# Fewer key pieces in the context stage, GpSimd work moved, and seven more filler matmuls in a two-layer decoder

**Profile.** One profiled execution on the slowest core, in us unless ns is written; L12 is line 12 of the kernel. 1 busy time (PEld: TensorE's weight loads), 2 busy tenths in 40 slices (PEclk: granted clock), 3 DMA queues, 4 the chain that ended last, 5 costly groups with the idle time before them and its releaser, 6 DMA issues.

```text
span 260.1 us, 5852 instructions; the slowest of 8 cores (254.0 to 260.1 us)
## 1 busy us (share of the span) xinstructions
PE 239.3 (92%) x2274; PEld 171.2 (66%) x2274; DVE 184.0 (71%) x427; ACT 150.1 (58%) x335; POOL 140.0 (54%) x170
## 2 busy tenths in 40 slices
PE   7599999879878999999999999999999999999980
PEld 3334564665656895545744887887887888888640
DVE  2796938992695575698868888768878677766344
ACT  1495817645658754357546758566676685667410
POOL 6054009995459765134322878777776657662111
PEclk9968759999999999999999999999999999999995
DMA  5999900000000000720000124304421441230000
GB/s 139 244 269 360 268 13 3 0 1 3 1 0 3 0 1 4 155 69 3 3 0 3 41 68 107 90 14 98 97 55 54 97 105 39 60 66 0 3 0 20
DMA packets 6377, 16.59 MB, mean 64 GB/s; under 512 B 1126, under 2 KB 2791, under 8 KB 5902
## 3 DMA queue, kind: packets, MB, share of 16 engines
q1 hardware_dynamic: 6350, 16.22, 24.4%
HBM read 8.36 MB, written 0.13 MB: 33 GB/s over the span
## 4 chain that ended last, share of the span: by engine, by line
PE 65%; DVE 21%; ACT 5%; POOL 3%; issue 3%; DMA 2%; SPq 0%; POOLq 0%; DVEq 0%; ACTq 0%
PE ps L563 8%; PE ps L1069 8%; PE ps L1055 5%; PE ps L1054 5%; PE ps L1024 5%; PE ps L1071 4%; DVE xmax L1966 3%; PE ps L1086 2%; DMA early<-in_early 2%; PE ps L650 2%; PE ps L641 2%; PE ps L947 2%; DVE wg_l L1645 2%; ACT home L1400 2%; PE ps L685 2%
## 5 line engine op out<-in xcount | busy, mean ns | idle before, releaser
L1467 POOL TENSOR_TENSOR pr_l<-home 128x512 f16<-128x512 f32 x67 | 64.4, 968 | 37.6 <-ACT home L1400 36.8
L1400 ACT ACTIVATE home<-ps 128x512 f32<-128x512 f32 (+1 forms) x84 | 47.4, 566 | 25.8 <-PE ps L1055 23.7
L1966 DVE TENSOR_REDUCE xmax<-ps 128x1 f32<-128x512 f32 x72 | 47.9, 683 | 9.6 <-PE ps L1024 8.4
L1069 PE MATMUL ps<-c_tok,home 128*128 128x194 f16 (+1 forms) x312 | 49.8, 247 | 0.6 <-DVE pr_l L2027 0.2
L1071 PE MATMUL ps<-c_tok,pr_l 128*128 128x97 f16 (+1 forms) x312 | 46.1, 206 | 0.0
L1054 PE MATMUL ps<-home,wg 128*128 128x256 f16 (+1 forms) x156 | 39.0, 273 | 0.1
L563 PE MATMUL ps<-quiet 128*128 128x512 bf16 x119 | 37.0, 423 | 1.3 <-POOL quiet L1469 1.3
L1069 PEld LDWEIGHTS ps<-c_tok,home 128*128 128x128 bf16 (+1 forms) x312 | 30.3, 97 | 4.5 <-DVE pr_l L2027 1.9
L1071 PEld LDWEIGHTS ps<-c_tok,pr_l 128*128 128x128 f16 (+1 forms) x312 | 30.4, 97 | 1.0
L1055 PE MATMUL ps<-raw_tok,wu 66*128 66x256 f16 (+1 forms) x104 | 26.0, 273 | 0.0
L563 PEld LDWEIGHTS ps<-quiet 128*128 128x128 bf16 x119 | 12.1, 107 | 10.4 <-issue 3.0
(11 more groups left out here) (333 smaller groups left out, 600.1 us busy)
## 6 DMA issues: line engine op xcount, KB each, us to landing
wg<-keys_h SPq DMA_DIRECT2D x6, 200.1 KB, 2.6
wg<-keys_l SPq DMA_DIRECT2D x6, 200.1 KB, 3.6
wg<-in_wg SPq DMA_DIRECT2D x1, 1088.0 KB, 16.4
wu<-in_wu SPq DMA_DIRECT2D x1, 1088.0 KB, 18.3
wd<-in_wd SPq DMA_DIRECT2D x1, 1088.0 KB, 22.5
wu<-keys_h SPq DMA_DIRECT2D x5, 200.1 KB, 3.8
wg<-ct SPq DMA_DIRECT2D x4, 200.1 KB, 3.0
home<-in_pack SPq DMA_DIRECT2D x1, 768.0 KB, 11.6
```

The lines of the kernel that those rows point to most:

```text
L1069: mm(o, xp_high(n, k_, q0, P), c_tok[0:k_, kt, :, :].rearrange("p a c -> p (a c)"), start=(p == 0 and j == 0 and t == 0), stop=False, skip ...
L1400: fn(xp[0:k_, n % 3, 0:w], bank(CROSS_BANK[n % 3], k_, 0, w), ACT.Exp, scale=XD ** -0.5).then_inc(xexp_done, 1)
L1467: sub = lambda to, a, b: g_.tensor_tensor(to, a, b, ALU.subtract)
L1966: red(xmax[:, q // 3, q % 3:q % 3 + 1], bank(b, P, 0, PARTS[q % 3][1]), AX.X, ALU.max).then_inc(xmax_read, 1)
```

**Starting point.**

| | us |
|---|---|
| median of 3 executions (lowest, highest) | 261.94 (261.58, 262.15) |
| the profiled execution | 262.14 |
| span of its slowest core, core 3 | 260.1 |
| TensorE busy in that span | 239.3 (92%) |
| VectorE, ScalarE, GpSimd busy | 184.0, 150.1, 140.0 |
| share of TensorE in the chain that ended last | 65% |
| fillers (L563), 119 of them, busy | 37.0 |

**Task.**

```python
# x: [8, 256, 128]; ctx_768: [8, 1601, 96]; mask: [8, 1601] (all float32 except the mask)
x = ln(x + attn0(x))                     # 16 heads of 8, rotary, causal
x = ln(x + xattn0(x, ctx))               # one head, 1601 keys      <- "context stage"
x = ln(x + experts(x))                   # 32 experts of 64 (8 used) + a shared one
x = ln(x + attn1(x))                     # 16 heads of 8, relative positions, causal
x = ln(x + xattn1(x, ctx, mask))         # 12 heads of 64, 1601 keys, key mask
x = ln(x + ffn(x))                       # 8 experts, softmax gate over 0.3
# in xattn1: k = (ctx @ Wk.T + bk).reshape(b, 1601, 12, 64)   <- the "key pieces"
```

**Change tried.** The context stage makes eight pieces, not ten: none behind pairs 5 and 6 of its seven pairs of key tiles. All later pieces move up by two numbers, so that the second self attention still makes six in the same places, and two more are made ahead of head 0: piece 22 in the place of two fillers, and piece 23 behind the last row maxima of head 0, where fillers go from five to three. GpSimd's sums of biases move from ahead of the context stage to behind the experts. Its parts of pieces 16 to 22 run together ahead of head 0, not one after each of heads 0 to 5; piece 23's runs after head 0. The first self attention gets seven fillers more: three in the wait for the slot copies, four in and around the value products.

```diff
-SIDE_JOBS = [("fold", 0)] + [("keys", j) for j in range(10)] + [job[1:] for job in IN_EXPERTS] + [("keys", j) for j in range(16, 24)] + [("fold", 3), ("fold", 4)]
+SIDE_JOBS = [("fold", 0)] + [("keys", j) for j in range(8)] + [job[1:] for job in IN_EXPERTS] + [("keys", j) for j in range(14, 23)] + [("fold", 3), ("keys", 23), ("fold", 4)]
-            return stage[j % 2] if j < 18 else kept[j - 18]
+            return stage[j % 2] if j < 16 else kept[(j - 16) % 7]
...
# TensorE
                 if pair[0] == 0:
+                    if i == 0:
+                        warm(3, SIDE)
                     pe.wait_ge(slot_act.sem, slot_act.at(i, 2))
...
-            FILL = (2, 0, 1, 0, 2), (1, 0, 3, 1, 4)
+            FILL = (2, 0, 2, 1, 2), (1, 0, 3, 1, 4)
...
                 values(i, 2)
+                if i == 0:
+                    warm(1, 3)
                 values(i, 3)
...
                 values(i, 4)
+                if i == 0:
+                    warm(1, 3)
                 values(i, 5)
...
                     project_first(0)
-                    warm(2, 7)
+                    keys(22)
                     for q in range(3):
...
                     if p >= 2:
                         context_values(p - 2)
-                    if p:
+                    if 0 < p < NPAIR - 2:
                         keys(p + 1)
                 context_values(NPAIR - 2)
-                keys(NPAIR + 1)
+                keys(NPAIR - 1)
                 context_values(NPAIR - 1)
...
-                keys(NPAIR + 2)
+                keys(NPAIR)
...
             def experts():
+                pe.wait_ge(pack2_in, 32)
...
                     max_part(0, q)
+                keys(23)
                 pe.wait_ge(xmax_read, 3)
+                warm(3, MISC)
                 fold(4)
-                warm(5, MISC)
                 max_row(0)
...
# ScalarE follows the same order; in its keys(j):
-                if 2 <= j <= 18:
+                if 2 <= j <= 16:
                     act.wait_ge(keys_made, j - 1)
+                if j == 23:
+                    act.wait_ge(keys_made, 17)
...
# GpSimd: from ahead of tokens_low() and the context stage to behind the experts
             pool.wait_ge(pack2_in, 32)
             ... five sums part(1) to part(5), the copy part(0), bias_k ...
...
+            for j in range(16, 23):
+                keys(j)
             for n in LOW_ON_POOL:
                 ...
-                if n % NPAIR == NPAIR - 1 and n // NPAIR < 6:
-                    keys(18 + n // NPAIR)
+                if n == NPAIR - 1:
+                    keys(23)
```

More of the change, by code:

```diff
@@ L74 @@
 SIDE = 2
-IN_EXPERTS = sorted([(c, "keys", 10 + k) for k, c in enumerate(KEYS_IN_EXPERTS)] + [(c, "fold", 1 + k) for k, c in enumerate(FOLDS_IN_EXPERTS)])
-SIDE_JOBS = [("fold", 0)] + [("keys", j) for j in range(10)] + [job[1:] for job in IN_EXPERTS] + [("keys", j) for j in range(16, 24)] + [("fold", 3), ("fold", 4)]
+IN_EXPERTS = sorted([(c, "keys", 8 + k) for k, c in enumerate(KEYS_IN_EXPERTS)] + [(c, "fold", 1 + k) for k, c in enumerate(FOLDS_IN_EXPERTS)])
+SIDE_JOBS = [("fold", 0)] + [("keys", j) for j in range(8)] + [job[1:] for job in IN_EXPERTS] + [("keys", j) for j in range(14, 23)] + [("fold", 3), ("keys", 23), ("fold", 4)]
 FOLD_AT = [SIDE_JOBS.index(("fold", k)) for k in range(5)]
@@ L254, in decoder @@
         stage = [rope[:, 0:CHUNKS[0][1]], qk[:].rearrange("p a n -> p (a n)")[:, 0:CHUNKS[0][1]]]
-        kept = [stage[0]] + [sel_bits[:].bitcast(F32)[:, 512 * k:512 * k + 401] for k in range(2)] + [w[:].rearrange("p a n -> p (a n)")[:, CTX:CTX + 401] for w in (wg32, wu32, wd)]
+        kept = [stage[0]] + [sel_bits[:].bitcast(F32)[:, 512 * k:512 * k + 401] for k in range(2)] + [w[:].rearrange("p a n -> p (a n)")[:, CTX:CTX + 401] for w in (wg32, wu32, wd)] + [stage[1]]
         def stage_of(j):
-            return stage[j % 2] if j < 18 else kept[j - 18]
+            return stage[j % 2] if j < 16 else kept[(j - 16) % 7]
         scaled = prod[:].rearrange("p a b n -> p (a b n)").bitcast(F16)[:, 0:XH * XD]
@@ L587, in keys @@
                     pe.wait_ge(kw_made, 1)
-                if j == 18:
+                if j == 16:
                     pe.wait_ge(before_copied, 2)
@@ L732, in tokens_before @@
                     pe.wait_ge(bias_made, 1)
-                    pe.wait_ge(side_used, KEYS_AT[18])
+                    pe.wait_ge(side_used, KEYS_AT[16])
                 else:
@@ L763, in self_attention @@
                 maxima(i, (6, 7))
-                side(i, 18)
+                side(i, 16)
                 shifts(i, 0)
@@ L768, in self_attention @@
                     warm(4, SIDE)
-                side(i, 19)
+                side(i, 17)
                 scores(i, (0, 1))
@@ L773, in self_attention @@
                 maxima(i, (10, 11))
-                side(i, 20)
+                side(i, 18)
                 if i == 0:
@@ L779, in self_attention @@
                     fold(0)
-                side(i, 21)
+                side(i, 19)
                 if i:
@@ L807, in self_attention @@
                 warm(1, 7)
-                side(i, 22)
+                side(i, 20)
                 values(i, 8)
@@ L818, in self_attention @@
                 values(i, 11)
-                side(i, 23)
+                side(i, 21)
                 warm((4, 3)[i], 7)
@@ L967, in experts @@
                     if c in KEYS_IN_EXPERTS:
-                        keys(10 + KEYS_IN_EXPERTS.index(c))
+                        keys(8 + KEYS_IN_EXPERTS.index(c))
                     elif c in FOLDS_IN_EXPERTS:
@@ L984, in experts @@
                         down(i)
-                keys(16)
+                keys(14)
                 warm(5, 7)
-                keys(17)
+                keys(15)
                 warm(2, 7)
@@ L1281, in self_attention @@
                     token_copies(1)
-                    keys(18)
+                    keys(16)
                     near_exps(0)
-                    keys(19)
+                    keys(17)
                 exps(i, 0)
                 exps(i, 1)
-                side(i, 20)
+                side(i, 18)
                 exps(i, 2)
@@ L1294, in self_attention @@
                 else:
-                    keys(21)
+                    keys(19)
                 exps(i, 4)
@@ L1535, in _ @@
             deviations(0, 1)
+            tokens_low()
+            keys(0)
+            keys(1)
+            for p in range(NPAIR):
+                if p % 2 == 0:
+                    pool.wait_ge(cexp_done, p + 1)
+                    w, k_ = (2 * SEQ, P) if p < NPAIR - 1 else (SEQ, LASTK)
+                    sub(pr_l[0:k_, p % RING, 0:w], pr[0:k_, p % RING, 0:w], pr_high(p)[0:k_, 0:w]).then_inc(clo_pool, 1)
+                if 0 < p < NPAIR - 2:
+                    keys(p + 1)
+            keys(NPAIR - 1)
+            both_deviations(1)
+            pool.wait_ge(normed.sem, normed.at(1, QT))
+            keys(NPAIR)
+            for c in range(EC + 1):
+                pool.wait_ge(gated, c + 1)
+                g_.tensor_tensor(unweighted(c), ga[:, c % 3, :], uc[:, c % 3, :], ALU.mult).then_inc(multiplied, 1)
+                if c in KEYS_IN_EXPERTS:
+                    keys(8 + KEYS_IN_EXPERTS.index(c))
             pool.wait_ge(pack2_in, 32)
@@ L1547, in _ @@
             POOL_OWN = 2
[L1548 to L1568, removed]
             pool.wait_ge(pool_own, 1)
```

**Effect.** New time over old: 0.9882, so faster.

The changed kernel takes 258.55 us (four executions, 257.59 to 259.22) against 262.04 before; the ratio is 0.9882, interval 0.9844 to 0.9920, a gain clear of the noise. Ratios, intervals and counts over all executions leave out those in which one half of the chip was slow, and a ratio is not the quotient of the two medians (0.9867 here). The profiled execution took 257.59 us.

What follows compares the result with a forecast made beforehand. Bounds: TensorE in the context stage's last third and the clock early in the first self attention. 261.94 - 1.35 - 0.9 + 0.4 = 260.1 us, or 256 with falls ended (a third); forecast 259.4, range 255.3 to 261.9.

Steps and rivals of the forecast that it cites:

- 260.1 us with the later fall of the clock still there: Whole kernel: 261.94 - 1.35 - 0.9 + 0.4 = 260.1 us if the later clock fall stays everywhere.
- 256 with it cured: Whole kernel: some 4 us less than 260.1 if fillers end the later clock fall on all cores; chance a third.
- the moved bias sums: GpSimd's bias sums, moved into a gap behind the experts; no time was put on them in the sum.
- the earliest fall: First self attention: fillers cure the first clock fall, so core 3 becomes like core 1, 0.9 us less.
- the gap as the cause: First self attention: the later clock fall follows a TensorE gap that no filler closes, so its cure was not sure.
- The fillers' cost, 0.4 us: First self attention: four fillers among value products cost up to 0.9 us, perhaps half hidden; three cost nothing; 0.4 in sum.
- Two pieces off the context stage, 1.35 us: Context stage's last third: two key pieces of 0.52 us and a 0.31 us wait leave TensorE's path, saving 1.35 us.
- Head 0 and the freed heads 0 to 5 cancel: Last cross attention: freed heads 0 to 5 and a start of head 0 late by some tenths cancel.

**Why the prediction held, and which of its steps failed.**

The forecast was 259.4 us, in a range from 255.3 to 261.9; the kernel takes 258.55. That the number is so near is partly luck. The forecast lay between two cases, 260.1 us with the later fall of the clock still there and 256 with it cured; the fall was cured, and the moved bias sums, which were priced at nothing, cost part of that again. Its own weights, two thirds and one third, give 258.7 and not 259.4. And the 256 was worked out too high: of the 6.1 us between core 3 and core 4, which kept its clock, 0.9 were already in the sum, so 5.2 and not 4 were left, which gives 254.9.

**The main cause.** The seven fillers keep TensorE's clock at 2.4 GHz in the first self attention, where five cores of eight had fallen to 1.2 GHz, the longest for about 10 us at once. The fillers alone, put into the kernel before, took it from 262.06 to 258.58 us, the time of the whole change; the change without them took 261.05 us, a ratio of 0.9969 with an interval that reaches 1. A core of the kernel before that kept its clock until the last microseconds ended at 254.0 us, and the slowest, which lost it twice, at 260.1. The Trainium skill, TensorE: Matmul & The Clock Gate, section "What's actually happening", says that a gate passes only part of the 2.4 GHz clock's pulses, according to how busy the engine has lately been; by that rule fillers that nobody reads can pay. The traces agree: before 44 us the profile shows seven falls on the eight cores of the kernel before, and one with the seven fillers alone.

**The clock: the mechanism right, the later fall misjudged.** The prediction said that the fillers cure the earliest fall (0.9 us) but not surely the later one, near 26 us, because no filler closes the gap ahead of it; it gave their ending both a third. They ended both, on all eight cores of the profiled execution. It is mainly the four fillers around the value products that end the later fall: alone they left it on no core of the profiled execution and took 259.8 us, while the three in the wait for the slot copies alone left it on six cores of its own profiled execution and took 261.6 us. The step that failed is the gap as the cause. The gap of core 0 is a wait of 1.4 us that the profile puts on nothing; cores 0 and 6 of the kernel before had it, but three more cores fell there with such waits of 0.6 us or less (cores 1, 3 and 7). With the four fillers alone two cores had waits of 0.9 and 1.0 us in the same work, and their clock stayed at 1.00. So the fillers ended the fall though the gap stayed open. In the changed kernel no such wait was left on any core; why, no run tells.

**The fillers' cost, 0.4 us: right.** From VectorE's last slot copy to its first residual sum, the first self attention nearly whole, cores with a full clock took 18.4 to 18.6 us before and 18.9 after.

**Two pieces off the context stage, 1.35 us: right, a little more.** With the bias sums in their old place, that stage takes 19.2 us from the second `x0q_l` (the low part of the second row tile's queries) to the division by the row sums, against 20.9 before: 1.7 us. Two readings behind the price were wrong without changing it: the pieces that go are those at 57.50 and 59.17 us, while the one at 60.85 us stays and only its wait of 0.31 us goes; and this part of the stage was not without real gaps, as TensorE waited 1.39 us for a low part of VectorE's on each of the eight cores.

**The moved bias sums, priced at nothing: this step failed.** The prediction looked only at the gap into which they went, behind the experts, not at the place that they left, between the first self attention and the context stage. There they had kept GpSimd's 128x1152 subtraction off a 128x128 operation of VectorE for whose result TensorE waits (it writes `xs`). Without them that operation took 2.31 us in place of 0.47 on every core; with the sums put back alone it took 0.47 again. Of those 1.84 us, 0.9 come back, since two of VectorE's splits behind it take 2.98 us and not 4.76. TensorE's wait for that operation, 1.8 us, was followed by a new fall of the clock at 36 to 44 us on four cores of eight, 1.0 us or more each: the stretch from the slot copies to the division lasted 45.8 us on four cores and 46.8 to 47.3 on those. With the sums back no core had that fall. So the 256 us that the prediction gave for a cured clock were not reached. The Trainium skill, GPSIMD Engine Reference, section "8. Key points", says that GpSimd shares its SBUF interfaces with VectorE and contends with VectorE's two-port modes and with operations that have two SBUF inputs. The traces agree in what slowed down and what did not: VectorE's maxima that read PSUM took 0.5 us each beside the same subtraction. Whether the slowed operation ran in such a mode, no trace shows.

**Head 0 and the freed heads 0 to 5 cancel: right.** GpSimd's seven parts fitted ahead of head 0, the first head of the last cross attention, with 1.37 us left of 6.83. On cores with a full clock the rest of the kernel, from the context stage's division on, took 196.8 us before (254.0 - 57.2) and 196.6 with the bias sums put back (252.7 - 56.1).

**The sum.** Beside the clock and the fillers, the other parts of the change were to bring 1.35 us; together they brought none that the time shows (258.55 against 258.58 with the fillers alone). Of the 2.6 us by which the context stage is shorter, 1.8 went to one operation, and four cores lost 1.0 us or more to the new falls. The core in the middle of all executions does show a part: 254.55 us against 255.2.

**What to carry to other kernels.**

Where some cores of a chip run the same program several us longer than others, look at the granted clock core by core and stretch by stretch before pricing any work: the slowest core sets the time, and a few idle-looking fillers ahead of each fall can be worth more than real work removed. A fall cured at one place leaves those at others, so count falls per core and over several executions, not only the time: three fillers made the middle core 2.1 us shorter and the time only 0.5, since two or more cores of eight still ran long in each execution. Before moving small GpSimd work away, see what it kept apart: the big GpSimd operation behind it moves up, and may run beside a short VectorE operation that everybody waits for.

**What was not expected of the hardware.**

- A short VectorE operation that reads and writes SBUF lasted until just after a large GpSimd subtraction that had begun just before it: from 35.13 for 2.31 us, beside one of 2.29 us from 35.07. GpSimd's five small sums on one partition did it no harm (0.47 us).
- The busy share doesn't tell whether the clock will fall. With the seven fillers alone, cores 3 and 7 were both busy for 3.27 of the 4 us from 24 us on; one fell to 0.59 in the next 4 us, the other stayed at 1.00.
- A wait of TensorE that nothing in the profile explains stands amid small matmuls of 9 columns, between 25 and 29 us. It took 1.4 us on two cores of the kernel before and 0.6 on a third, 1.4 on one core with the three fillers, 1.1 on two in the change without fillers, 0.9 and 1.0 on two with the four, and 0.5 to 0.7 on three with all seven alone. What it is stays open.
- The same kernel loses its clock on other cores from one execution to the next, and the slowest of eight sets the time. With the bias sums put back, the core in the middle of four executions stood at 253.0 us, while the time went from 256.4 to 260.2 us, set in two of them by one core of 257.4 and 258.1 us.
